# Five of 25 depthwise taps computed by TensorE with diagonal weights, in a fused window-attention and MLP kernel

**Profiler page.** How to read it: one execution, slowest core, us unless ns; L and a number is a source line. 1 busy time by engine, 2 the same in 40 slices (tenths; PEclk the granted TensorE clock), 3 DMA queues, 4 the chain that set the end, 5 groups by cost and what they waited for, 6 DMA issues and landing times.

```text
span 548.8 us, 10117 instructions; the slowest of 8 cores (540.1 to 548.8 us)
## 1 busy us (share of the span) xinstructions
PE 492.3 (90%) x3324; PEld 471.7 (86%) x3324; DVE 338.8 (62%) x923; ACT 313.4 (57%) x693; POOL 303.3 (55%) x406
## 2 busy tenths in 40 slices
PE   5498888887887888999999999999999999999991
PEld 3387777776777877999999999999999999999991
DVE  8689999999797645235365274374474845735324
ACT  4388888888788444454443544544545445455540
POOL 5988888886455001455365464554654646546451
PEclk9689999999899755999999999999999999999996
DMA  8644555554223202101011020020020200000000
GB/s 207 160 118 99 115 115 128 141 111 105 47 66 98 82 15 81 30 1 32 0 34 52 1 78 7 1 85 1 2 85 0 77 2 1 26 1 27 1 26 21
DMA packets 21204, 31.24 MB, mean 57 GB/s; under 512 B 2622, under 2 KB 11966, under 8 KB 21152
## 3 DMA queue, kind: packets, MB, share of 16 engines
q1 hardware_dynamic: 21152, 30.60, 21.3%
HBM read 16.48 MB, written 6.89 MB: 43 GB/s over the span
## 4 chain that ended last, share of the span: by engine, by line
PE 68%; DVE 19%; issue 4%; ACT 3%; DMA 3%; POOL 2%; SPq 1%; DVEq 0%; POOLq 0%; ACTq 0%
PE bank L594 26%; PE bank L607 26%; DVE conv L821 5%; DVE nscore L863 4%; PE bank L544 4%; PE bank L514 2%; PE bank L446 2%; PE bank L570 2%; PE bank L484 2%; ACT prob L709 2%; DVE x_in L887 2%; DVE k_all L848 1%; DMA q_stack<-q_lo 1%; PE bank L573 1%; PE bank L497 1%
## 5 line engine op out<-in xcount | busy, mean ns | idle before, releaser
L1085 POOL TENSOR_TENSOR k_room<-x_in,h_hi 128x392 fp32r<-128x392 f32 (+2 forms) x144 | 148.0, 1028 | 148.9 <-ACT x_in L750 143.5
L747 ACT ACTIVATE h_hi<-bank,vecs 128x392 fp32r<-128x392 f32 (+2 forms) x144 | 80.4, 559 | 161.4 <-PE bank L594 161.3
L594 PE MATMUL bank<-z_hi,w1h 128*128 128x392 f32 (+2 forms) x288 | 95.7, 332 | 1.0 <-DVE z_lo L969 0.9
L594 PE MATMUL bank<-z_lo,w1h 128*128 128x392 f32 (+2 forms) x288 | 94.0, 326 | 0.0
L594 PE MATMUL bank<-z_hi,w1l 128*128 128x392 f32 (+2 forms) x288 | 93.9, 326 | 0.0
L607 PE MATMUL bank<-h_hi,w2h 128*128 128x392 f32 (+2 forms) x288 | 93.6, 325 | 0.0
L607 PE MATMUL bank<-k_room,w2h 128*128 128x392 f32 (+2 forms) x288 | 93.5, 325 | 0.0
L607 PE MATMUL bank<-h_hi,w2l 128*128 128x392 f32 (+2 forms) x288 | 93.4, 324 | 0.0
L750 ACT ACTIVATE x_in<-bank,vecs 128x392 f32<-128x392 f32 (+2 forms) x144 | 79.3, 551 | 0.0
L514 PE MATMUL bank<-vt,probt 98*98 98x98 f32 x576 | 68.7, 268 | 0.0
L709 ACT ACTIVATE prob<-nscore,nmax 98x196 f32<-98x196 f32 x144 | 57.8, 452 | 11.3 <-DVE nmax L863 10.4
(11 more groups left out here) (107 smaller groups left out, 885.0 us busy)
## 6 DMA issues: line engine op xcount, KB each, us to landing
x_in<-in_xa SPq DMA_DIRECT2D x12, 294.0 KB, 5.2
k_room<-k_all SPq DMA_DIRECT2D x24, 147.0 KB, 2.5
proj_in<-relu_d SPq DMA_DIRECT2D x9, 392.0 KB, 3.5
relu_d<-relu SPq DMA_DIRECT2D x18, 147.0 KB, 4.1
q_stack<-q_hi SPq DMA_DIRECT2D x24, 98.0 KB, 2.0
y<-in_xr SPq DMA_DIRECT2D x4, 392.0 KB, 5.2
out<-r SPq DMA_DIRECT2D x4, 392.0 KB, 2.7
y<-in_xr SPq DMA_DIRECT2D x4, 336.0 KB, 3.4
```

Source lines behind the costliest of these rows:

```text
L594: mm = pe.matmul(hid[f % 2][:, 0:T], w[:, k, f * P:(f + 1) * P], x[:, k, :], start=n == 0, stop=n == 3 * KT - 1)
L747: act.activation(h_hi[:, b % HRING, 0:T], hid[f % 2][:, 0:T], ACT.Gelu, bias=col("b1", f)).then_inc(a_g, 1)
L1085: pool.tensor_tensor(h_lo[:, b % HRING, 0:T], h_f[b % 3][:, 0:T], h_hi[:, b % HRING, 0:T].bitcast(F32), ALU.subtract).then_inc(g_hl, 1)
```

**Timings so far.**

| what | value |
|---|---|
| time, median of 3 runs | 548.44 us (547.64 to 550.67) |
| the profiled execution | 550.6 us |
| its span, slowest core | 548.8 us (cores: 540.1 to 548.8) |
| PE busy | 492.3 us (90%) |
| DVE busy | 338.8 us (62%) |
| ACT busy | 313.4 us (57%) |
| POOL busy | 303.3 us (55%) |

**Task.**

```python
for i in range(NH):
    if i > 0:
        feat = feat + chunks[i]
    q, k, v = jnp.split(_conv1x1(feat, Wqkv[i], bqkv[i]), [16, 32], axis=1)
    q = depthwise_conv5x5(q, Wdw[i], padding=2) + bdw[i]
    attn = softmax(einsum('bcn,bcm->bnm', q, k) * SCALE + bias[i])
    feat = einsum('bdm,bnm->bdn', v, attn)
    feats.append(feat)
src2 = _conv1x1(relu(concatenate(feats, axis=1)), Wproj, bproj)
x = layernorm(src + src2, norm1_w, norm1_b)
h = _conv1x1(gelu(_conv1x1(x, Wfc1, bfc1)), Wfc2, bfc2)
return layernorm(x + h, norm2_w, norm2_b)
```

**Patch.** VectorE takes 13 taps where it took 15, GpSimd 7 products where it had 5, and ScalarE's five tap products go. The last five taps become five TensorE products of 196 columns each, with 128 x 128 diagonal weights, summed in PSUM. ScalarE makes the five diagonals once per head, from a 128 x 128 identity that is loaded at the start, and copies the sum to SBUF with the convolution's bias; GpSimd adds it last in its chain. The product of q of the next turn is issued at the end of the step before the one where it was. The attention product moves 66 columns where it moved 98, but for the last turn. Weight pieces are loaded and split 3, then 1 a turn, then 4 in the last (before: 2 a turn), in other staging tiles, and the residual of the second pair is loaded after the turns.

```diff
 FIRST_STEP, LAST_STEP = Q_AT - UPT, UNITS + FEAT_LAG + 1
-DVE_TAPS, POOL_TAPS = 15, 5
-TAPS_BY = {-1: 7, 0: 11, 1: DVE_TAPS}
-ACT_TAPS_AT = (-2, -1, -1, 0, 1)
+DVE_TAPS, POOL_TAPS, PE_TAPS = 13, 7, 5
+TAPS_BY = {-1: 6, 0: 9, 1: DVE_TAPS}
+SUM_AT = -1
+DIAG_AT = {0: (0,), 1: (1,), 2: (2,), 3: (3, 4)}
 Q_SPLIT_AT = 3
-ACT_TAPS = len(ACT_TAPS_AT)
-POOL_ORDER = [("own", 0), ("own", 1)]
-for tap_number in range(max(POOL_TAPS - 2, ACT_TAPS)):
-    POOL_ORDER += [("act", tap_number)] if tap_number < ACT_TAPS else []
-    POOL_ORDER += [("own", tap_number + 2)] if tap_number + 2 < POOL_TAPS else []
-CONV_STEPS, POOL_STEPS = DVE_TAPS + 2, 2 * POOL_TAPS - 1 + ACT_TAPS
+CONV_STEPS, POOL_STEPS = DVE_TAPS + 2, 2 * POOL_TAPS
+PIECES_AT = [3] + [1] * (TURNS - 2) + [4]
 LN0 = UNITS - 7
 LN0_PROJ, LN0_STATS, LN0_SQUARE = LN0, (LN0 + 3, LN0 + 5, LN0 + 7), LN0 + 3
...
@@ -179,7 +177,8 @@
         wv = sb("wv", [P, HEADS, P])
         nbias = sb("nbias", [HALF, HEADS, 2, N])
         vecs = sb("vecs", [P, NVEC])
-        ident = sb("ident", [HALF, HALF])
+        eye = sb("eye", [P, P])
+        ident = eye[0:HALF, 0:HALF]
         small = sb("small", [P, 12])
         mean_f = small[:, 0:1]
         scrap = sb("scrap", [P, 1])
...
@@ -190,8 +189,11 @@
         x_in = [sb(f"x_in{g}", [P, GROUP, N]) for g in range(GROUPS)]
         qpad = sb("qpad", [P, PADW, PADW])
         conv = [sb(f"conv{b}", [P, N]) for b in range(2)]
-        conv_pool, tap = sb("conv_pool", [P, N]), sb("tap", [P, N])
-        tap_act = [sb(f"tap_act{b}", [P, N]) for b in range(2)]
+        conv_pool = sb("conv_pool", [P, N])
+        tap_room = sb("tap_room", [P, 2 * N])
+        tap = [tap_room[:, 0:N], tap_room[:, N:2 * N]]
+        diag, conv_pe = sb("diag", [P, PE_TAPS, P]), sb("conv_pe", [P, N])
         q_hi, q_lo = (sb(n, [P, N], F32R) for n in ("q_hi", "q_lo"))
         q_stack = [sb(f"q_stack{b}", [P, ROWS, N], F32R) for b in range(2)]
...
@@ -229,7 +231,9 @@
         sq, sq2 = (sb(n, [P, KT * TM]) for n in ("sq", "sq2"))
         both = lambda name, shape, dt=F32: [sb(f"{name}{w}", shape, dt) for w in (1, 2)]
-        tsum, tsum_hi, tsum_lo = both("tsum", [P, TM]), both("tsum_hi", [P, TM], F32R), both("tsum_lo", [P, TM], F32R)
+        tsum = sb("tsum1", [P, TM]), tap_room
+        tsum_hi, tsum_lo = both("tsum_hi", [P, TM], F32R), both("tsum_lo", [P, TM], F32R)
         vcol, rcol = both("vcol", [HALF, 4]), both("rcol", [HALF, 4])
         rcol_hi, rcol_lo = both("rcol_hi", [HALF, 4], F32R), both("rcol_lo", [HALF, 4], F32R)
         rdiag = [[sb(f"rdiag_{n}{w}", [HALF, TM], F32R) for n in ("hi", "lo")] for w in (1, 2)]
...
@@ -307,13 +312,13 @@
         PIECE = 512
-        stage = [t[:, 0:PIECE] for t in (*z, r, sq)]
+        stage = [t[:, 0:PIECE] for t in (z[1], r, sq2, y[1])]
         pieces = []
         for src, hi, lo, width in ((wpt, wph, wpl, KT * C), (w1t, w1h, w1l, KT * FF), (w2t, w2h, w2l, FB * C)):
             fl = [t[:, :, :].rearrange("p a b -> p (a b)") for t in (hi, lo)]
             for c in range(0, width, PIECE):
                 pieces.append((src[:, c:c + PIECE], fl[0][:, c:c + PIECE], fl[1][:, c:c + PIECE]))
-        PER_TURN = -(-len(pieces) // (TURNS - 3))
+        assert sum(PIECES_AT) == len(pieces)
         @block.sync
         def _(sp):
...
@@ -383,13 +388,16 @@
             load_x(0, 0)
             sp.dma_start(wq[:, :, :].rearrange("p a b -> p (a b)"), wqkv[:, 0:QW]).then_inc(s_wq, 16)
             sp.dma_start(vecs[:, :], vec[:, :]).then_inc(s_vec, 16)
+            await_(s_eye0, 1)
+            sp.dma_start(ident, ident_in[:, :]).then_inc(s_eye, 16)
+            sp.dma_start(eye[HALF:P, HALF:P], ident_in[0:P - HALF, 0:P - HALF]).then_inc(s_eye, 16)
             sp.dma_start(wk[:, :, :].rearrange("p a b -> p (a b)"), wqkv[:, QW:QW + HEADS * P]).then_inc(s_wk, 16)
             sp.dma_start(wv[:, :, :].rearrange("p a b -> p (a b)"), wqkv[:, QW + HEADS * P:QW + 2 * HEADS * P]).then_inc(s_wv, 16)
             load_x(1, 0)
             sp.dma_start(nbias[:, :, :, :].rearrange("p a b c -> p (a b c)"), bias[:, :]).then_inc(s_tab, 16)
-            sp.dma_start(ident[:, :], ident_in[:, :]).then_inc(s_tab, 16)
             load_x(2, 0)
-            for n in range(PER_TURN):
+            for n in range(PIECES_AT[0]):
                 load_piece(n)
             for t in ALL_TURNS:
                 if t.t == TURNS - 1:
...
@@ -407,16 +415,18 @@
                     await_(p_v, t.chunks0 + CHUNKS)
                     load_x(t.g, t.head + 1)
-                for n in range(PER_TURN * (t.t + 1), min(PER_TURN * (t.t + 2), len(pieces))):
+                for n in range(sum(PIECES_AT[:t.t + 1]), sum(PIECES_AT[:t.t + 2])):
                     load_piece(n)
                 if t.t == 0:
                     residual(0)
-                    residual(1)
             store_last(2)
             load_proj(1)
             for p in range(GROUP, NPAIRS):
                 store_last(p)
+            await_(g_split, len(pieces))
+            residual(1)
             for c in range(NPAIRS + 1):
                 if c + 2 < NPAIRS:
...
@@ -447,6 +457,13 @@
                                    start=p == 0, stop=p == GROUP - 1)
                 mm.then_inc(p_q, 1)
+            def conv_sum(t):
+                pe.wait_ge(a_q, t.t + 1)
+                pe.wait_ge(a_dg, PE_TAPS * DIAGS[t.t])
+                for n in range(PE_TAPS):
+                    mm = pe.matmul(front[:, 0:N], diag[:, n, :], tap_of(DVE_TAPS + POOL_TAPS + n), start=n == 0, stop=n == PE_TAPS - 1)
+                mm.then_inc(p_tap, 1)
             def k_product(t, n):
                 w = CHUNK_PAIRS[n]
                 if t.chunks0 + n == 0:
...
@@ -462,7 +479,7 @@
                 if t.chunks0 + n == 0:
                     pe.wait_ge(s_wv, 16)
                 if n == 0:
-                    pe.wait_ge(a_q, t.t + 1)
+                    pe.wait_ge(a_ps, t.t + 1)
                 else:
                     pe.wait_ge(a_v, t.chunks0 + n)
                 for p in range(CHUNK_PAIRS[n]):
...
@@ -486,7 +503,7 @@
             def transposes(unit):
                 if unit == 0:
-                    pe.wait_ge(s_tab, 32)
+                    pe.wait_ge(s_eye, 32)
                 pe.wait_ge(a_e, unit + 1)
                 if unit >= 2:
...
@@ -511,8 +528,9 @@
                 for h in range(2):
                     for n in range(2):
                         to, v = MIX_T + DV * (2 * half + h), DV * (4 * p + 2 * n + h)
-                        mm = pe.matmul(mix[pair % 2][0:HALF, to:to + MOVED], probt[unit % 2][:, h, HALF * n:HALF * (n + 1)],
-                                       v_flat[t.t % 3][:, v:v + MOVED], start=n == 0, stop=n == 1)
+                        w = MOVED if t.t == TURNS - 1 else DV
+                        mm = pe.matmul(mix[pair % 2][0:HALF, to:to + w], probt[unit % 2][:, h, HALF * n:HALF * (n + 1)],
+                                       v_flat[t.t % 3][:, v:v + w], start=n == 0, stop=n == 1)
                 mm.then_inc(p_o, 1)
             def turn_back(pair):
...
@@ -608,12 +626,11 @@
                                        start=f == 0 and n == 0, stop=f == FB - 1 and n == 2)
                 mm.then_inc(p_c, 1)
+            q_product(ALL_TURNS[0])
             for s in range(FIRST_STEP, LAST_STEP):
                 t, k = front_of(s)
                 if 0 <= s + SCORES_LEAD < UNITS:
                     scores(s + SCORES_LEAD)
-                if t and k == Q_AT:
-                    q_product(t)
                 if t and k in K_AT:
                     k_product(t, K_AT.index(k))
                 if t and k in V_AT:
@@ -626,6 +643,11 @@
                     attend(s - ATTEND_LAG)
                 if ended(s - TURN_LAG):
                     turn_back((s - TURN_LAG) // 2)
+                if t and k == Q_AT:
+                    conv_sum(t)
+                nt, nk = front_of(s + 1)
+                if nt and nk == Q_AT:
+                    q_product(nt)
                 if s in LN0_STATS:
                     stats(0, LN0_STATS.index(s), 1)
...
@@ -663,19 +685,18 @@
                     act.wait_ge(g_conv, t.t * POOL_STEPS)
                 act.activation(qpad[:, 2:2 + WR, 2:2 + WR], src, ACT.Identity, bias=col("bq", t.head)).then_inc(a_q, 1)
-            def tap_product(t, n):
-                if n == 0 and t.t == 0:
+            def diagonal(t, n):
+                if t.t == 0 and n == 0:
+                    act.wait_ge(s_eye, 32)
                     act.wait_ge(s_setv, 1)
-                if n < 2 and t.t > 0:
-                    act.wait_ge(g_conv, t.t * POOL_STEPS)
-                if n >= 2:
-                    act.wait_ge(g_conv, t.t * POOL_STEPS + added_by("act", n - 2))
-                act.wait_ge(a_q, t.t + 1)
-                k = DVE_TAPS + POOL_TAPS + n
-                act.activation(win(tap_act[n % 2][:, :]), tap_of(k), ACT.Copy, scale=col("dw", t.head * TAPS + k)).then_inc(a_tap, 1)
+                elif n == 0:
```

(60 more changed lines are left out.)

**Forecast.** VectorE was taken to bind the turns, 13.43 us busy of 14.28; a turn of about 13.4 us saves 9 us over ten to eleven turns, less 1 us at the start, giving 540 us, from 530 to 549.

**After the run.** Run time went up by 0.55%.

The changed kernel took 552.48 us against 550.07 for the kernel before, medians of 11 runs each taken side by side; the ratio is 1.0055, 95% interval 1.0035 to 1.0075. So it is half a per cent slower, where 540 us was forecast. In some executions, of either kernel, the cores of one die (0 to 3, or 4 to 7) ran at a lower granted clock and took longer (two of the eleven here, at 595 us), so the ratios with an interval leave these out, and for the first four experiments, where most executions were of this kind on cores 4 to 7, the mean span of cores 0 to 3 is given too.

The account below looks back on a forecast made before the run.

Parts of the forecast that it names:

- VectorE loses about 0.7 us of work a turn: VectorE's chain in each turn: two taps taken off it save about 0.7 us a turn.
- The step that failed: TensorE in each turn: 1.7 us of added half products against 2.2 us waiting for VectorE, handing back about 0.2 us.
- early q product: Each turn: q product one step earlier lets ScalarE copy after its exponentials, saving most of VectorE's 0.5 us wait.
- a turn was to lose 0.9 us: Each turn, from about 20 to 175 us: 14.28 us was to become about 13.4 us.
- the 9 us that were forecast: All turns together: 9 us were to go over ten to eleven turns.
- The strongest way to the slower side: TensorE's order: 1.7 us tap sum delays scores by 1 us and more than VectorE saves; about 553 us; slower 0.10.
- the longer stretch at half clock: After the turns, clock 0.5 between 196 and 216 us: ragged work lengthens this stretch, part of the about 553 us case.
- Its weight of one in ten: Whole kernel: the chance of 0.10 given to a slower result, beside 0.77 for faster by over 0.5%.
- The start was charged with 1 us: Kernel start: ScalarE waits for the identity's transfer and makes five diagonals before its first copy, charged 1 us.

Follow-up runs that it names:

- the first four experiments: Changed kernel with one tap product, 551.88 us; tap sum a step later, 561.81; q product back, 564.24; kernel before with early q product, 552.76.

**Why the prediction was wrong.**

The main cause: the five taps did not leave the path when they left VectorE and ScalarE, they came back onto it as TensorE's work. With four of the five diagonal products taken out and nothing else changed, an undisturbed turn fell from 14.19 to 13.34 us, 0.85 us for 1.4 us of products. At that rate all five, 1.73 us, cost about 1.06 us a turn (an estimate from these numbers). With them a turn was 14.19 us against 14.27 before, although VectorE was busy for 12.70 us of it instead of about 13.4.

- The forecast that VectorE loses about 0.7 us of work a turn was right: its busy time fell from 13.43 to 12.70 us.
- The step that failed: the 1.7 us tap sum was set against the 2.2 us a turn that TensorE waited for VectorE, and only 0.2 us of it was charged. That term was too small by a factor of about five. Idle time summed over a turn can't be spent where one likes. TensorE's waits, 0.4 to 0.8 us each, stood one by one ahead of scores products, each waiting for VectorE to read the scores before, and the tap sum went in elsewhere, into a stretch where TensorE was busy already (4.5 us long before the change, by the trace of its slowest core). With q product and tap sum that stretch is 8.5 us with one gap of 0.07, and the scores and the k product at its end are what ScalarE and VectorE wait for. The whole change but for the early q product made the turn longer: 14.70 against 14.27 us, where 0.5 us less was forecast (0.7 off VectorE less 0.2). The Trainium skill, "TensorE: Matmul & The Clock Gate", section "Step-by-step: what each phase is for", says that matmuls stay in program order and that only weight loads are pulled ahead. The trace agrees: in the changed kernel's chain the scores at 141.50 us follow the tap sum's end at once, in the order of the program.
- The early q product was taken to save most of a wait of 0.5 us. On the kernel before, it alone saved 0.21 us a turn, since VectorE then waited 0.62 us for the scores behind it, and made the kernel 3.5 us faster (552.76 against 556.26 us on one chip; 540.5 against 545.4 in the mean of cores 0 to 3). The turns explain 2.3 us of this. In the changed kernel, where putting it back into its own step lengthened the turn from 14.19 to 14.70 us, it was worth 0.51 us a turn. The direction was right, and the size about half on the kernel before.
- Taken together a turn was to lose 0.9 us and lost 0.08. Over ten to eleven turns that is the 9 us that were forecast and did not come.
- The strongest way to the slower side was named: the tap sum in TensorE's order makes scores late by more than VectorE saves. It had the tap sum's cost right in kind, and its time was very near, 553 us against 552.5 measured, but the closeness is partly luck. The cost did not exceed what VectorE saves together with the early q product, as the turn still fell by 0.08 us. And the longer stretch at half clock that it also named did not show in the profiled executions set side by side: between the first copy of the projection's input and the MLP the clock was at the lower level for 22.2 us in the mean of the cores in both, though for 26.0 in another execution of the changed kernel. Its weight of one in ten was too low. Not the net turn but smaller costs carried the time past that of before.
- These smaller costs were not looked for where they lay. The new load schedule of the weight pieces was read as neutral. It puts four pieces of 256 KB into the last turn, just ahead of the stores that the first projection waits for. With two pieces a turn, as before the change, the stretch from the last padded q copy to the projection's input was 10.8 us in the mean, against 11.7 and 12.2 in two executions of the changed kernel and 10.9 before the change, the MLP started at 210.9 us in the mean against 212.6 and 213.3 and 209.4 before the change, and the kernel took 551.27 us against 552.61. The Trainium skill, "DMA: Bandwidth & Descriptors", section "Latency and other measured facts", gives 0.2 us as the mean latency of HBM and 2 us under high load. The traces agree in the direction: on the slowest cores a store of the same size and place landed in 2.04 us without the four pieces and in 3.97 with them. Whether HBM or the shared queue is what slowed it, no run separates.
- The start was charged with 1 us, for the identity's transfer and the first five diagonals. The first padded q copy came 0.8 us later in the mean of the cores, and the third 0.5 us.
- One cost stays open. 31 of 72 turns were stretched to over 14.3 us, where 5 of 72 were before, together about 1.5 us a core more. All 31 go with a last q stack that landed after 3.4 to 5.1 us instead of the usual 2.0; in the other 41 turns it landed within 3.2 us. Why they land late more often was not found; with two pieces a turn, as before the change, 27 of 72 turns were still stretched.

**What to carry to other kernels.**

Before work is moved to an engine that looks idle, lay the chain of a period beside that engine's order and ask what stands behind the new work, instead of setting its length against the summed idle time. Here 1.4 us of products cost 0.85 us a turn on an engine that waited 2.2 us in it. When two edits come together, time each alone: moving the q product was worth 3.5 us by itself, and the rest of the change consumed it. And a load that is needed late should not be issued just ahead of a store that the next stage waits for.

**What the runs showed that was not expected.**

- Undisturbed turns are exact, to 0.03 us over cores and chips: 14.27 before, 14.06 with the early q product (but 14.25 in one turn of nine), 14.70 with all of the change but the early q product, 14.19 with the whole change, 13.34 with one tap product. This settles differences that the kernel's time, which moves by some us from run to run, can't.
- The tap sum takes 3.63 us for its ten half products in each of the first two turns, as in the rows of the slowest core's chain below, and 1.73 later. The granted clock reads 1.00 over the first of these two and 0.50 over the second.

```profile
8.81 3.63 PE bank L464 x10
...
21.91 3.63 PE bank L464 x10
```

- Narrowing the attention product from 98 to 66 columns saved almost nothing: eight half products take 0.71 us in the chain before and 0.67 after. The weight load of each is the same, 98 x 98 and 167 ns in the median.
- With the tap sum one step later, turns of the same kernel differ by up to 0.85 us in a pattern of three (14.22, 14.37, 13.52 us), where the changed kernel's undisturbed turns are of 14.18 to 14.20 us, but for one of 14.01.
